# Early slots, placement queues and the first query stack of an attention and expert layer, rearranged

### Which function is being tuned?

```python
x = x + attn(layernorm(x))          # x: (16, 512, 128), 16 heads of 8
x = x + ffn(layernorm(x))

# attn(x): lora_linear(x, W, b, A, Bm) = x @ W.T + b + x @ A.T @ Bm.T * (1 / 8)
Q, K, V = (lora_linear(x, ...) for each of q, k, v)      # (b, s, 16, 8)
scores = einsum('bqhd,bkhd->bhqk', Q, K) / sqrt(8)
scores = scores + slopes[None, :, None, None] * rel[None, None, :, :]
out = einsum('bhqk,bkhd->bqhd', softmax(scores), V).reshape(b, s, 128)
return x + rezero * lora_linear(out, Wo, bo, Ao, Bo)

# ffn(x): 8 experts of width 256, the best 2 of 8 by softmax(x @ gate_w + gate_b)
h = relu(einsum('nc,ech->neh', xf, w1) + b1)
expert_out = einsum('neh,ehc->nec', h, w2) + b2
return einsum('ne,nec->nc', weights, expert_out)
```

### What does the change do?

The first group's query stack is projected, split and added up in two halves of 256 queries, each half in a bank of its own, and the first two slots wait for the first half alone. The projections, values and turnings of the early slots are dealt out by side, one after another, and four sides (11 to 14) get two matmuls on constant data. The normalisation of the second batch moves from GpSimd to ScalarE. `v_copy` gets a tile of its own. The loads of w1 and w2 move from behind the placement of the first maxima to the front of the SyncE queue; a group's high parts are sent as soon as they are rounded, ahead of the low parts; group 2 is placed from ScalarE's queue.

```diff
+FIRST_PARTS = ((0, slice(0, S)), (1, slice(0, S // 2)), (1, slice(S // 2, S)))
+FIRST_BANKS = (4, 5, SMALL_BANK)
-    names = {-1: ["xn0"], 1: ["v0"], 2: ["xn1"], 5: ["v1"], ...
+    names = {-1: ["xn0"], 1: ["v0"], 2: ["xn1"], 4: ["v1"], ...
-V_IN_SLOT = (1, 5)
-WHOLE_IN_SLOT = {0: 1, 3: 2, 4: 3}
+V_FROM_SIDE = (2, 9)
+XN1_SIDE = 4
+WHOLE_FROM_SIDE = {1: 0, 2: 5, 3: 7}
+WARM_SIDES = {11: 2, 12: 2, 13: 2, 14: 2}
...
+        def place_group(eng, k):
+            b, g = k // G, k % G
+            heads = slice(PART_ROWS * g, PART_ROWS * (g + 1))
+            for i, (stack, his, lo) in enumerate(((Kst[b], (0, 2), 1), (Qst[b], (0, 1), 2))):
+                m = 2 * b + i
+                eng.wait_ge(hi_ready, m + 1)
+                for n in his:
+                    eng.dma_start(stack[n:P:KINDS, g, :].bitcast(F32), whole_hi[heads, m, :].bitcast(F32))\
+                       .then_inc((k_placed, q_placed)[i][k], 16)
+                eng.wait_ge(parts_ready[b], i + 1)
+                eng.dma_start(stack[lo:P:KINDS, g, :].bitcast(F32), whole_lo[heads, m, :].bitcast(F32))\
+                   .then_inc((k_placed, q_placed)[i][k], 16)
...
             sp.dma_start(b2[:, :], d["b2"]).then_inc(b_in, 16)
+            sp.dma_start(w1[:, :, :], d["w1"].rearrange("e c h -> c e h")).then_inc(w1_in, 16)
+            sp.dma_start(w2[:, :, :], d["w2"].rearrange("e (k p) c -> p (e k) c", p=P)).then_inc(w2_in, 16)
             sp.wait_ge(consts_ready, 1)
             place_consts(0)
-            for k in range(1, G - 1):
-                place_group(k)
+            place_group(sp, 1)
             for k in range(STEPS // QT):
...
                 if k == 0:
-                    place_group(G - 1)
+                    place_group(sp, G - 1)
                     place_consts(1)
-                    sp.dma_start(w1[:, :, :], d["w1"].rearrange("e c h -> c e h")).then_inc(w1_in, 16)
-                    sp.dma_start(w2[:, :, :], d["w2"].rearrange("e (k p) c -> p (e k) c", p=P)).then_inc(w2_in, 16)
                 if k + G < GROUPS:
-                    place_group(k + G)
+                    place_group(sp, k + G)
...
-            def normalise_x1():                      # GpSimd
+            def scales_of_x1():
...
-                link(pool.tensor_scalar(c, mv[:, QT:, 0], -1.0, None, ALU.mult))
-                for q in range(QT):
-                    last = pool.tensor_scalar(xn[1][:, q, :], x_in[1][:, q, :], c[:, q:q + 1], y[:, q:q + 1], ALU.add, ALU.mult)
-                last.then_inc(x1_normalised, 1)
+                link(pool.tensor_tensor(c, mv[:, QT:, 0], y, ALU.mult))
+                link(pool.tensor_scalar(shift[:, :], c, -1.0, None, ALU.mult))
...
-            def project_first(n):                    # TensorE
+            def project_first(part):
+                n, cols = FIRST_PARTS[part]
                 qk = 1 - n
-                bank = PS[:, RING_BANKS[n], :]
-                pe.matmul(bank, stack_w[:, qk, :], xnT[0][:, :], start=True, stop=False)
-                pe.matmul(bank, slope_r[:, qk * C:(qk + 1) * C], slope_r[:, 2 * C:], start=False, stop=True).then_inc(projected, 1)
+                bank = PS[:, FIRST_BANKS[part], cols]
+                pe.matmul(bank, stack_w[:, qk, :], xnT[0][:, cols], start=True, stop=False)
+                pe.matmul(bank, slope_r[:, qk * C:(qk + 1) * C], slope_r[:, 2 * C + cols.start:2 * C + cols.stop], start=False, stop=True)\
+                  .then_inc(projected, 1)
...
-            def fill_side(t, side):
-                if t in WHOLE_IN_SLOT:
-                    project_whole(WHOLE_IN_SLOT[t], side)
-                for b, at in enumerate(V_IN_SLOT):
-                    if t == at and side == 0:
+            def fill_side(n):
+                for m, first in WHOLE_FROM_SIDE.items():
+                    if n - first in (0, 1):
+                        project_whole(m, n - first)
+                for b, first in enumerate(V_FROM_SIDE):
+                    if n == first:
                         fill(f"v{b}")
+                        pe.wait_ge(built_dve, 3)
                         v_half(b, 0)
-                    if t == at and side == 1:
+                    if n == first + 1:
                         pass_small(f"v{b}")
-                if t == 2 and side == 0:
+                if n == XN1_SIDE:
                     pass_small("xn1")
+                if n in WARM_SIDES:
+                    pe.wait_ge(hi_ready, WHOLE)
+                    keep_warm(WARM_SIDES[n], CTX_BANK)
...
+                        if t == QT // 2 and side == 0:
+                            pe.wait_ge(built_dve, 3)
                         score(t, 2 * side)
                         score(t, 2 * side + 1)
...
+            def normalise_x1():                      # ScalarE
+                act.wait_ge(x1_newton, 4 * NEWTON + 2)
+                for q in range(QT):
+                    last = act.activation(xn[1][:, q, :], x_in[1][:, q, :], ACT.Identity, bias=shift[:, q:q + 1],
+                                          scale=nr[:, 1, QT + q:QT + q + 1])
+                last.then_inc(x1_normalised, 1)
...
-                if t in V_IN_SLOT:
-                    copy_v(V_IN_SLOT.index(t))
+                for side in range(2):
+                    done = 2 * t + side - 1
+                    if done in V_FROM_SIDE:
+                        copy_v(V_FROM_SIDE.index(done))
+                    if 2 * t + side == XN1_SIDE:
+                        copy_small("xn1", xnT[1][:, :])
+                    for m, first in WHOLE_FROM_SIDE.items():
+                        if done == first:
+                            split_hi(m)
+                    if 2 * t + side == 1:
+                        normalise_x1()
                 if t == 2:
-                    copy_small("xn1", xnT[1][:, :])
-                if t in WHOLE_IN_SLOT:
-                    split_hi(WHOLE_IN_SLOT[t])
+                    place_group(act, 2)
...
-            build_first(1, Qst[0][:, 0, :])          # VectorE, with part and cols as above
-            dve.wait_ge(weights_ready, 3)
-            dve.tensor_scalar(WT[:, 0, :], WT[:, 0, :], QK_SCALE, None, ALU.mult).then_inc(weights_ready, 1)
+            for part in (1, 2):
+                build_first(part, Qst[0][:, 0, FIRST_PARTS[part][1]])
```

### Where does the old version spend its time?

The page is one execution under the profiler, slowest core; times in us unless marked ns, Lnnn a source line. Parts: engine busy times, 40 slices in busy tenths (PEclk is TensorE's granted clock), DMA queues, the critical chain, the costliest instruction groups (busy, mean ns, idle before and its releaser), DMA issues.

```text
span 192.7 us, 3403 instructions; the slowest of 8 cores (183.1 to 192.7 us)
## 1 busy us (share of the span) xinstructions
PE 176.5 (92%) x1291; PEld 100.6 (52%) x1291; DVE 128.2 (67%) x288; ACT 106.1 (55%) x201; POOL 34.1 (18%) x49
## 2 busy tenths in 40 slices
PE   7788779898399989998999989999999999999991
PEld 2333435432122334433444433445999999898891
DVE  1867876677166799999998993327629966423442
ACT  0425332766256799999789799822443625452320
POOL 8037932735003900000000000000000000000000
PEclk9999965555555699999999999859999999999999
DMA  3724132769310201100000000000000000100001
GB/s 96 177 55 82 41 108 62 150 160 301 101 44 5 82 3 53 32 7 0 5 3 5 0 7 1 3 0 0 2 3 0 0 3 0 54 0 3 0 2 54
DMA packets 8083, 8.22 MB, mean 43 GB/s; under 512 B 1721, under 2 KB 6017, under 8 KB 7938
## 3 DMA queue, kind: packets, MB, share of 16 engines
q1 hardware_dynamic: 7696, 7.40, 14.8%
q10 hardware_dynamic: 370, 0.60, 1.3%
HBM read 3.67 MB, written 0.52 MB: 22 GB/s over the span
## 4 chain that ended last, share of the span: by engine, by line
PE 65%; SPq 14%; DMA 7%; DVE 4%; POOL 4%; ACT 2%; issue 2%; DVEq 0%; POOLq 0%
PE PS L650 17%; PE PS L763 15%; PE PS L632 14%; SPq L365 11%; PE PS L673 5%; PE PS L675 4%; PE PS L674 4%; DMA probs<-in_consts 4%; PE PS L516 3%; DVE rowmax L947 3%; DMA x_in<-in_x 2%; ACT probs L835 1%; PE PS L511 1%; POOL const_rows L464 1%; SPq L377 1%
## 5 line engine op out<-in xcount | busy, mean ns | idle before, releaser
L947 DVE TENSOR_REDUCE rowmax<-PS 128x2 f32<-128x1024 f32 x64 | 75.3, 1220 | 18.4 <-PE PS L617 18.1
L835 ACT ACTIVATE probs<-PS 128x512 f32<-128x512 f32 x128 | 67.7, 595 | 19.7 <-PE PS L632 18.8
L650 PE MATMUL PS<-probs,V 128*32 128x256 f32 x512 | 47.8, 452 | 1.7 <-ACT full L843 1.7
L632 PE MATMUL PS<-Qst,Kst 32*128 32x512 f32 x128 | 41.8, 575 | 4.6 <-DMA Qst<-nm_lo 3.5
L617 PE MATMUL PS<-Kst,Qst 32*128 32x512 f32 x128 | 37.7, 590 | 1.7 <-DMA Qst<-whole_lo 0.7
L632 PEld LDWEIGHTS PS<-Qst,Kst 32*128 32x128 f32 x128 | 17.5, 210 | 33.3 <-ACT probs L835 14.2
L895 ACT ACTIVATE probs<-PS,b 128x512 f32<-128x512 f32 x28 | 19.2, 688 | 21.3 <-PE PS L675 20.7
L1019 DVE SCALAR_TENSOR_TENSOR x_in<-PS,weight,x_in 128x128 f32<-128x128 f32 x56 | 15.8, 344 | 20.2 <-PE PS L763 20.1
L763 PEld LDWEIGHTS PS<-w,probs 128*128 128x128 f32 x224 | 26.8, 192 | 1.0
L763 PE MATMUL PS<-w,probs 128*128 128x128 f32 x224 | 27.0, 275 | 0.0
L650 PEld LDWEIGHTS PS<-probs,V 128*32 128x32 f32 x512 | 11.0, 116 | 20.8 <-ACT probs L835 11.1
(11 more groups left out here) (104 smaller groups left out, 144.7 us busy)
## 6 DMA issues: line engine op xcount, KB each, us to landing
w<-in_w SPq DMA_DIRECT2D x1, 1024.0 KB, 10.0
Kst<-whole_hi SPq DMA_DIRECT2D x14, 64.0 KB, 2.1
Qst<-whole_hi SPq DMA_DIRECT2D x14, 64.0 KB, 2.1
x_in<-in_x SPq DMA_DIRECT2D x2, 256.0 KB, 5.1
probs<-in_consts ACTq DMA_DIRECT2D x1, 512.0 KB, 7.8
out<-x_in SPq DMA_DIRECT2D x2, 256.0 KB, 2.3
Kst<-whole_lo SPq DMA_DIRECT2D x7, 64.0 KB, 2.1
Qst<-whole_lo SPq DMA_DIRECT2D x7, 64.0 KB, 2.1
```

Source lines behind the costliest of these rows:

```text
L632: pe.matmul(st_bank(J * w + i), Kst[b][rows, g, q * P:(q + 1) * P], Qst[b][rows, g, :], start=True, stop=True).then_inc(st_ready, 1)
L650: last = pe.matmul(ctx_bank[32 * j:32 * j + 32, queries], values[:, at:at + 32], probs[:, w % PROBS_RING, j, queries], start=first, stop=l ...
L835: act.activation(probs[:, w % PROBS_RING, B_HEADS[i], :], st_bank(n), ACT.Exp)\
L947: dve.reduce_max(rowmax[k % 2][:, 2 * p:2 * p + 2, q], PS[:, 2 * p:2 * p + 2, :], AX_X).then_inc(max_taken, 1)
```

### How fast was the old version?

| | |
|---|---|
| median of 3 runs | 196.36 us (195.36 to 197.42) |
| the profiled execution's own time | 194.51 us |
| its span, core 3 (the slowest) | 192.7 us |
| spans of the cores, 0 to 7 | 187.4, 183.7, 183.2, 192.7, 186.6, 183.1, 188.4, 183.4 us |
| mean granted TensorE clock, cores 0 to 7 | 0.914, 0.923, 0.931, 0.875, 0.914, 0.959, 0.916, 0.933 |
| busy on core 3 | TensorE 176.5, VectorE 128.2, ScalarE 106.1, GpSimd 34.1 us |

### What happened to the run time?

Faster: a run takes 6.4% less time than it did.

| | before | after |
|---|---|---|
| median | 196.35 us (195.36 to 197.42, 4 runs) | 184.18 us (182.87 to 189.96, 4 runs) |
| ratio, with its 95% interval | | 0.936 (0.924 to 0.948) |
| the profiled execution's own time | 194.51 us | 182.87 us |
| its span, core 3 | 192.7 us | 181.0 us |
| spans of the cores, 0 to 7 | 183.1 to 192.7 us | 177.9, 179.6, 179.4, 181.0, 179.7, 177.0, 180.6, 179.9 us |

Faster by 12.2 us.

What follows compares the result with a forecast made beforehand. TensorE at half clock between 24.5 and 66 us of core 3 was taken as the bound, with a hold on the SyncE queue inside it. From 196.4 us, 15.3 less gives 181 us, range 175 to 189.

Steps and rivals of the forecast that it cites:

- Two limits, half clock and the queue: Core 3, 24.5 to 66 us: TensorE at half clock, and inside that 7.23 us on one SyncE issue behind the weight loads.
- I expect the clock to hold.: Core 3, 24.5 to 66 us: with gaps in the sides filled, TensorE keeps its full clock, where it was granted 0.51.
- some core: A core may still lose its clock for part of the stretch, which would give about 188 us.
- The sum: Core 3 from 24.5 us: 22 maxima at about 1.2 us, 26.4 us in place of 41.7, 15.3 us off.
- near 175 us: Cores other than 3, already near 183 us, lose the 6.7 us stall and some low clock and end near 175.
- The query stack in halves, about half a microsecond: Building the first query stack in halves is worth about half a microsecond.
- The late constants, 2 us, mostly hidden, with perhaps one gap: Weight loads beside the constants' load delay it 2 us, mostly hidden, perhaps opening one gap in the early sides.
- The rival: Late constants stall the early sides, the clock falls as before and sooner, placements come later: 199 us; chance of slower 0.04.

### Why was the prediction right in its direction and 3 us short?

**The main cause.** The gain of 12.2 us comes from two things that need each other: 2 MB of expert weights no longer stand in the DMA queue ahead of the second group's row maxima, and the early sides (the two halves of each slot, the kernel's unit of attention work) bring TensorE's full clock back sooner. The kernel was held where pass B of the second group of heads waits for its negated maxima. These travel on the SyncE queue; ahead of them stood the placement of group 4 (the first group of the second batch), and ahead of that the weights, behind which one issue took 7.23 us. With the loads put back into that place and all else changed, the kernel took 194.49 us, no faster than before (195.09 on the same chip, ratio 1.003, 0.989 to 1.017). With the loads alone moved it took 189.67 us (0.987, 0.969 to 1.004). So moving the loads is what the gain cannot do without, and the rest of the change turns a part of it into the whole: in the changed kernel TensorE's full clock is back at 37 to 41 us on the six cores that lose it early, with the loads alone moved the slowest core was still at half at 58 us. Without the eight matmuls on constant data the kernel took 187.55 us. What the other parts bring, such as group 2 on ScalarE's queue, the high parts sent first and the work dealt out by side, was not tried one by one.

**Two limits, half clock and the queue.** The prediction named both, and both were there. What it did not see is how they are tied: a core that runs faster ahead of the queue's wait only waits longer in it (4.5 to 8.9 us with the loads put back, 2.4 to 6.7 before), and the wait takes the clock away again, on all eight cores of that run.

**"I expect the clock to hold."** This is the step that failed. On six of eight cores the clock fell between 21 and 24 us; in the kernel before seven had lost it by 26 us. Core 3 ran at 0.50 from 24.5 to 40 us. The prediction had allowed for "some core" that loses the clock, at about 188 us. The fall came behind a wait of TensorE at side 4, the first half of the third slot: 0.8 to 0.9 us on four of the six cores, 1.6 on core 6, 2.3 on core 3. The change moves the second batch's normalisation (1.65 us) to ScalarE, ahead of the copy of the values that TensorE needs a bank from. With six matmuls on constant data put in there all eight cores of the profiled execution kept the full clock to 25 us and seven to 40 us. So the clock can be kept at this place, but that the gap took it is argued, not shown: cores 5 and 7 waited 0.9 and 0.8 us there without the six matmuls and kept the clock to 41 us, and with them core 4 still waited 1.3 us and kept it. The Trainium skill, TensorE: Matmul & The Clock Gate, section "Loop structure matters more than you think", shows a loop in which a long DMA wait between every matmul makes TensorE go cold. The run with the loads put back agrees for its DMA wait of 4.5 to 8.9 us, behind which core 3 ran at 0.50 for 13.5 us; for waits of 0.8 us no run here settles it.

**The sum.** The forecast was 22 row maxima, the VectorE reductions by which progress through pass A is counted, at 1.2 us apiece in place of 41.7 us, 15.3 us off core 3. The pace at full clock that it read from the trace, 31 maxima in 33.8 us or 1.09 us apiece, is a misreading: four of those 31 VectorE instructions are no maxima, and 27 make 1.25 us apiece. The sum goes by 1.2 and is not touched by it, and that pace was about right (22 maxima in 26.2 us, 1.19 us apiece, from 40 us on). What it lacks is the time at half clock: 9 maxima took 15.5 us there, 4.7 us more than at 1.2 apiece, and core 3 came to 24.5 us with two maxima fewer, some 2.4 us. By this estimate 8 of the 15.3 us are left; core 3 was 9.0 us ahead at the last maximum. Another 2.7 us came from where no forecast looked: core 3 of the kernel before ran at half clock from 125 to 130 us, and that of the kernel after did not. No run isolates that, and it may be chance, so a part of the closeness of 181 to 184.18 us is luck. 15.3 forecast, 11.7 measured on the profiled core, 12.2 in the medians. On the mean of the eight cores the spans fell by 6.7 us: the slowest core, for which the sum was made, had the most to gain.

**The other cores "near 175 us".** They had stood at 183.1 to 188.4 us, not all near 183, and ended at 177.0 to 180.6 us. On core 5, which kept its clock to 42 us, the wait of 6.7 us for the second group's maxima shrank to 2.2 us and did not go, since group 4's placement is still sent ahead of them; its clock fell to half there, from 42.5 to 46 us. 175 us is what cores 1 and 7 reached with six matmuls on constant data at side 4, where the clock never fell (means of 0.996). The kernel itself was no faster in that run, 186.90 us, as other cores lost the clock in that second wait and the slowest core sets the time.

**The query stack in halves, about half a microsecond.** Not to be told from nothing: a wait of 0.6 us ahead of the first score is gone, the first maximum of core 3 starts 0.3 us earlier than before the change, and with the stack built whole the kernel took 185.23 us against 184.18.

**The late constants, 2 us, mostly hidden, with perhaps one gap.** On core 3 GpSimd's copy of them started at 15.09 us and not at 12.61, and the wait of 2.3 us at side 4 followed. But over all cores the mean went from 12.4 to 13.6 us only, and with the loads put back it was 13.2 us; much of core 3's 2.5 us is scatter. The rival, in which late constants make the clock fall as before and sooner and the kernel ends slower, was half right: the clock fell, whether by late constants is not shown, and the freed queue outweighed it.

### What carries over to other kernels?

Where two limits follow one another, undo each part alone before crediting either: here the denser work was worth nothing as long as a queue decided when the next wait would end, and the queue alone, by the medians, less than half. A bulk load in the queue that also carries small, urgent transfers is charged to the urgent ones; put it where nothing urgent follows. And when a clock is kept by filling one gap, look at once for the next wait that the faster core will run into.

### What did the runs show of the hardware?

- A transfer issued first on a queue did not land as if it were alone: with 2 MB of weights issued behind the constants on ScalarE's queue, GpSimd's copy of the constants began at 14.6 us (mean of eight cores), no sooner than with the weights on the SyncE queue beside them (13.6 us in the kernel after, 13.5 to 14.2 us in four more kernels that load them there). With the weights sent late it began at 12.4 and 13.2 us. Why was not tried. The Trainium skill, DMA: Bandwidth & Descriptors, section "Issuing engines are not separate DMA queues", says that transfers from all engines run on the same 16 DMA engines and interleave; the traces agree as far as neither queue shielded the constants.
- Issuing a large load also holds the engine that issues it. ScalarE took 0.97 to 3.21 us on the eight cores to issue the second megabyte, and on core 6, with 3.21 us, it could not begin its table load before 9.41 us. Two cores of that run were at half clock from 12.5 us on, before the first slot; that the issues caused it is not shown.
- Equal waits did not bring equal clocks. In the kernel after, six cores waited 0.8 to 0.9 us at side 4: four were at half clock by 23.5 us, two kept the full clock to 41 us. In the wait for the second group's maxima, 2.0 us on core 7 and 2.2 us on core 5 of the kernel after were followed by some 14 and 3.5 us at half clock; with six matmuls on constant data at side 4, cores 1 and 7 waited 2.0 us there and never lost it.
- How soon the clock comes back differed widely between cores with the same program: without the matmuls in sides 11 to 14, core 4 was at 0.97 from 40 to 58 us and core 6 at 0.50, both with TensorE busy for 15.34 of the 15.5 us before.
